# Issuing the five loads of the node features ahead of ScalarE's search

## The chip, the cores and the metric

The kernel runs on one core of a Trainium2 chip. A core has TensorE (PE), VectorE (DVE), ScalarE (ACT), GpSimd (POOL), SyncE (SP) and 16 DMA engines that they share. Each of the engines runs its own list of instructions in order, and they meet only at semaphores. The metric is the device time of one execution in microseconds (us), taken as the median of three runs.

## The reference

A graph of N = 6250 nodes with 128 features and E = 206250 edges (src, dst), sorted by dst. The core of what is computed:

```
h  = relu(layernorm(x))
g  = relu(segment_sum(norm * (h @ W1)[src], dst) + b1)
g  = relu(segment_sum(norm * (g @ W2)[src], dst) + b2)
x  = x + (h + g) / 2
h  = relu(layernorm(x))
agg = segment_sum(edge_attr_64, dst)              # 206250 x 64 -> 6250 x 64
x  = x + mlp(concat(h, agg, u[0]))                # 256 -> 256 -> 256 -> 128
```

where norm is 1/sqrt(deg[src] * deg[dst]).

## The kernel before

The program is a row of stages, each a block that all engines leave together. The first one, the setup, ends at about 285 us of the profile and is the only one that the change touches. After it the kernel builds a dense adjacency matrix and multiplies with it (the first layer), and then runs the second layer and the MLP over the stored matrix.

In the setup four things run side by side.

**The sums of the edge attributes** (agg). The edges are cut into 54 units of 3840 edges, in nine turns of six (TURNS, AU). For each unit SP loads the attributes into one of six buffers (`load_unit`, L368, 960 KB; every sixth unit in two DMAs), DVE builds a one-hot operand from `relT` (`make_hot`, L455), PE runs 30 matmuls, which the trace has as 60 records (`sum_unit`, L743), and DVE adds the result into agg (`add_unit`, L469). SP loads unit n+6 only when unit n has been summed. DVE is two units ahead with the operand. For the first two turns (12 units) DVE runs a plain loop. Then it waits for `s_x` >= 80, that is for all five loads of the node features, and goes on with units between which other small work is placed (m = 0, 1, ...): for m = 0 to 6 the statistics of the layernorm on `h`, at m = 15 a wait for the loaded edge indices, at m = 17 a wait for the end of ScalarE's search.

**What the sums need first.** `relT` is the transposed list of targets. PE transposes it in four pieces (L772), and ACT copies each from PSUM (L654). PE may fill a third piece only after ACT has copied the first. Only then can DVE build the first operand, and PE sum the first unit.

**ScalarE's search** for the first edge of each of the 6272 node slots. `count_rows(b)`, for b = 0 to 6, compares the heads of 1375 blocks of edges with seven columns of targets (L627, seven instructions), and then tells POOL which blocks to fetch. POOL fetches them with seven indirect DMAs (L420), and `recount_rows(b)` counts inside of them (L642). `count_rows` starts when the four pieces of `relT` are copied.

**The node features.** `h` (6250 x 128, float32) is loaded by ACT in five DMAs: four of 12 tiles each (`load_nodes_part`, L620, 768 KB, rows of 512 bytes) and the last 106 rows (L663, 53 KB). The four stand behind count_rows(0) to (3), the last behind the fourth, and behind that the four loads of the edge indices (L667, L669).

ACT's list starts with waits for the first small loads of SP and for DVE's memset of h's last tile (`s_pad`), then come the loads of W1 and b1 (L649, L651), the copies of relT (L654), and the search. A DMA is issued by its engine as one instruction of the list, and what stands behind it waits until the issue is done.

Of the kernel before, what the change touches and what calls it, by code (L numbers as in the profile page):

```python
# [25 lines left out]
P = 128  # L26
N, F = 6250, 128
E = 206250
HI = -(-N // P)
NP = HI * P  # L30
TAIL = N - (HI - 1) * P
# [57 lines left out]
def build(nc, x, src, dst, attr, W1, b1, W2, b2, u, w1, c1, w2, c2, w3, c3, out):  # L89
    with ExitStack() as top:  # L90
        def sb(name, shape, dt, ctx=top):
            return ctx.enter_context(nc.sbuf_tensor(name, shape, dt))
# [4 lines left out]
        def sem(name, ctx=top):  # L97
            return ctx.enter_context(nc.semaphore(name))
# [118 lines left out]
        h = sb("h", [P, HI, F], F32, operand_ctx)  # L217


        with ExitStack() as ph:  # L220
# [88 lines left out]
            s_x = sem("s_x1", ph)  # L309
# [308 lines left out]
            def _(act):  # L618
                def load_nodes_part(a, b):
                    act.dma_start(h[:, a:b, :], x[a * P:b * P, :].rearrange("(c p) f -> p c f", p=P)).then_inc(s_x, 16)  # L620

                def count_rows(b):

                    for k in range(b * SB, (b + 1) * SB):
                        if k >= CR:
                            act.wait_ge(s_counted, k - CR + 1)
                        nc.scalar.activation(cmp[:, k % CR, :], heads_b[:, :], ACT.Sign, bias=tgt[:, k:k + 1], scale=-1.0,  # L627
                                             accum_out=sign[:, k:k + 1]).then_inc(s_counted, 1)
                    act.wait_ge(s_counted, (b + 1) * SB)
                    ks = slice(b * SB, (b + 1) * SB)  # L630
                    nc.scalar.activation(row_i[:, ks], sign[:, ks], ACT.Relu, bias=half[:, :], scale=0.5
                                         ).then_inc(s_rows_i, 1)
                    nc.scalar.activation(cnt[:, ks], sign[:, ks], ACT.Relu, bias=half[:, :], scale=0.5
                                         ).then_inc(s_row_f, 1)

                def recount_rows(b):

                    act.wait_ge(s_rows[b], 16 * SB)
                    for k in range(b * SB, (b + 1) * SB):
                        if k >= CR:  # L640
                            act.wait_ge(s_recounted, k - CR + 1)
                        nc.scalar.activation(again[:, k % CR, :], rows[:, k % (RB * SB), :], ACT.Sign,  # L642
                                             bias=tgt[:, k:k + 1], scale=-1.0, accum_out=sign2[:, k:k + 1]
                                             ).then_inc(s_recounted, 1)
# [4 lines left out]
                act.dma_start(W1_sb[:, :], W1).then_inc(s_w, 16)  # L649
                with nc.allow_non_contiguous_dma(reason="a bias, one element per partition"):  # L650
                    act.dma_start(b1_sb[:, :], b1.rearrange("(p a) -> p a", a=1)).then_inc(s_w, 16)  # L651
                for f, (t, c, n) in enumerate(AFILL):
                    act.wait_ge(s_aturned, f + 1)
                    nc.scalar.copy(relT[:, t:AT:2, c:c + n].rearrange("p q c -> p c q"),  # L654
                                   tp[:, f % 2, 0:n * AH].rearrange("p (c q) -> p c q", q=AH)
                                   ).then_inc(s_akept, 1)
                act.wait_ge(s_heads_b, 2)
                for b in range(HI // SB):
                    count_rows(b)
                    if b < 4:  # L660
                        load_nodes_part(b * 12, b * 12 + 12)
                    if b == 3:
                        act.dma_start(h[0:TAIL, HI - 1, :], x[(HI - 1) * P:N, :]).then_inc(s_x, 16)  # L663
                        act.wait_ge(s_arel, 2)
                        act.wait_ge(s_heads_p, -(-NSR // 512))
                        for to, of in ((dst_i, dst), (src_i, src)):
                            act.dma_start(to[:, 0:EC], of[0:P * EC].rearrange("(p c) -> p c", p=P)).then_inc(s_edges, 16)  # L667
                            with nc.allow_non_contiguous_dma(reason="the last edges, one per partition"):
                                act.dma_start(to[0:ET, EC:EC + 1], of[P * EC:E].rearrange("(p c) -> p c", c=1)  # L669
                                              ).then_inc(s_edges, 16)  # L670
                    if b >= 2:
                        recount_rows(b - 2)
# [990 lines left out]
```

## Time and profile before

| | |
|---|---|
| device time, median of 3 runs | 1203.99 us (1203.61 to 1205.3) |
| span of the profiled execution | 1226.5 us |
| time of the profiled execution beyond its span | not given |
| setup stage in the profile | 0 to 285.4 us |
| PE, DVE, ACT, POOL busy, share of the span | 89%, 59%, 49%, 22% |

The profiled execution's span alone is 22.5 us longer than the median of the timed runs. The busy shares are means over all stages. For this change only the first 285 us matter. There PE is mostly busy with the sums, and the idle stretches of PE lie at 51 to 126 us and at 254 to 290 us.

### The profile page before, as it was taken

Reading aid. Unit: us, or ns where it says so; the run is one execution under the profiler, and the core shown is the slowest. Engines: PE = TensorE matmul, PEld = TensorE weight load, DVE = VectorE, ACT = ScalarE, POOL = GpSimd, SP = SyncE. Lnnn points to the kernel's source line nnn. Section 1 sums busy time; section 2 is a strip of 40 time slices with the busy share of each in tenths; the row PEclk is TensorE's granted clock in tenths of the full one; section 3 lists DMA queues with packets and bytes.
Section 4 is the critical chain, followed back from the end, with each engine's and each line's share of the span. In section 5 each row is a group of like instructions: output and inputs, shape, how many; then the busy total and the mean of one; then the engine's idle time right before and its main releaser. Section 6 shows DMA issues by size and latency. Waiting matters only on the chain. (4 is left out here: it accounts for less than half of the span.)

```text
span 1226.5 us, 29959 instructions
## 1 busy us (share of the span) xinstructions
PE 1087.3 (89%) x9678; PEld 713.1 (58%) x9679; DVE 721.1 (59%) x1190; ACT 603.0 (49%) x1353; POOL 273.8 (22%) x195
## 2 busy tenths in 40 slices
PE   4777999985799999999999995479999999999995
PEld 3766998984666666666666652244444444444442
DVE  4433876644999999999999935612333332223323
ACT  3989125613788888888888842401122211221222
POOL 3745000435594222222232003100000000000000
PEclk9977999986799999999999997779999999999997
DMA  6975789840356555555555569967677777777710
GB/s 221 312 246 170 251 273 331 282 137 17 116 185 204 189 193 192 193 192 193 192 193 192 192 202 282 337 196 237 216 233 237 230 233 246 240 237 246 245 42 17
DMA packets 227114, 255.86 MB, mean 209 GB/s; under 512 B 14106, under 2 KB 192399, under 8 KB 226920
## 3 DMA queue, kind: packets, MB, share of 16 engines
q1 hardware_dynamic: 112244, 147.77, 37.8%
q10 hardware_dynamic: 109828, 96.49, 24.4%
q0 software_dynamic: 4976, 10.71, 2.8%
q8 instruction: 42, 0.69, 0.2%
q14 instruction: 24, 0.20, 0.0%
HBM read 164.95 MB, written 90.00 MB: 208 GB/s over the span
## 5 line engine op out<-in xcount | busy, mean ns | idle before, releaser
L977 ACT CAST adj_all<-win_p 128x392 f32 x784 | 340.2, 499 | 55.2 <-issue 33.2
L1027 PEld LDWEIGHTS win_p<-adj_all,st 128*128 128x128 f16 x3136 | 214.4, 101 | 145.6 <-ACT adj_all L977 30.4
L1027 PE MATMUL win_p<-adj_all,st 128*128 128x98 f16 x3136 | 255.7, 212 | 23.9 <-ACT adj_all L977 17.3
L926 DVE TENSOR_TENSOR st<-iota_lo,code 128x2048 f16 x196 | 243.4, 1242 | 15.9 <-ACT code L966 8.1
L1589 PE MATMUL dense_p_b<-adj_all,g_hi 128*128 128x512 f16 (+1 forms) x637 | 231.3, 371 | 18.4 <-issue 18.0
L743 PE MATMUL agg_p<-ahot,arows 128*64 128x64 f32 x3240 | 216.7, 232 | 32.4 <-issue 24.3
L1042 PE MATMUL dense_p<-adj_all,g_hi 128*128 128x448 f16 x686 | 240.6, 351 | 1.4 <-DVE total L937 0.7
L1042 PE MATMUL dense_p<-adj_all,g_lo 128*128 128x448 f16 x686 | 241.2, 352 | 0.0
L743 PEld LDWEIGHTS agg_p<-ahot,arows 128*64 128x64 f32 x3240 | 209.5, 147 | 39.9 <-issue 38.9
L1589 PE MATMUL dense_p_b<-adj_all,g_lo 128*128 128x512 f16 (+1 forms) x637 | 231.1, 371 | 0.0
L926 DVE TENSOR_TENSOR adj_all<-iota_mv,code 128x1568 f16 x196 | 192.1, 980 | 0.0
L1589 PEld LDWEIGHTS dense_p_b<-adj_all,g_hi 128*128 128x128 f16 x637 | 63.4, 100 | 97.7 <-issue 38.1
L1589 PEld LDWEIGHTS dense_p_b<-adj_all,g_lo 128*128 128x128 f16 x637 | 63.5, 100 | 74.8 <-issue 15.4
L1489 ACT ACTIVATE z<-zz_p,c_sb 128x512 f32<-128x512 f32 (+1 forms) x52 | 34.2, 662 | 145.3 <-PE zz_p L1551 83.8
L469 DVE TENSOR_TENSOR agg<-agg,agg_p 64x44 f32 x162 | 31.3, 193 | 119.7 <-PE agg_p L743 64.4
L1365 POOL DMA_DIRECT2D out_dram<-xt x12 | 9.1, 760 | 373.3 <-DVE xt L1446 373.3
L1439 DVE SCALAR_TENSOR_TENSOR a<-z 128x512 f32<-128x512 f32 (+1 forms) x52 | 34.3, 661 | 93.9 <-ACT z L1489 93.9
L174 POOL CAST start_i<-start 112x2 int32 (+1 forms) x16 | 55.2, 3449 | 147.3 <-PE code_p L1015 147.2
L455 DVE TENSOR_TENSOR ahot<-iota_w,relT 128x1320 f32<-128x1320 f32 x54 | 84.6, 1573 | 2.8 <-issue 2.2
L1042 PEld LDWEIGHTS dense_p<-adj_all,g_hi 128*128 128x128 f16 x686 | 67.2, 98 | 7.8 <-issue 1.9
L627 ACT ACTIVATE cmp<-heads_b,tgt 128x1375 f16<-128x1375 int16 x49 | 69.8, 1427 | 0.0
L1042 PEld LDWEIGHTS dense_p<-adj_all,g_lo 128*128 128x128 f16 x686 | 65.9, 96 | 4.4
(189 smaller groups left out, 883.4 us busy)
## 6 DMA issues: line engine op xcount, KB each, us to landing
adj_d<-adj_all ACTq DMA_DIRECT2D x14, 5488.0 KB, 19.5
adj_all<-adj_d SPq DMA_DIRECT2D x11, 6272.0 KB, 23.5
arows<-in_edge_attr_dram SPq DMA_DIRECT2D x45, 960.0 KB
adj_all<-adj_d ACTq DMA_DIRECT2D x1, 6272.0 KB, 35.3
disb<-dis_d SPq DMA_DIRECT2D x24, 256.0 KB, 5.3
arows<-in_edge_attr_dram SPq DMA_DIRECT2D x9, 640.0 KB
h<-in_x_dram ACTq DMA_DIRECT2D x4, 768.0 KB
hT_d<-hT ACTq DMA_DIRECT2D x12, 256.0 KB, 5.7
```

The source lines that it names most:

```text
L174: nc.gpsimd.tensor_copy(start_i[:, h, :], start[:, bass.ds(i * 4 + 2 * h, 2)]).then_inc(indices, 1)
L455: nc.vector.tensor_tensor(hot[:, k % AS, 0:AQ * AC * AW].rearrange("p (e n) -> p e n", n=AW), iota_w[:, :].unsqueeze(1).to_broadcast([P, A ...
L469: nc.vector.tensor_tensor(agg[:, bass.ds(at[q], AW)], agg[:, bass.ds(at[q], AW)], agg_p[0:EF, k % AS, q * EF:q * EF + AW], ALU.add).then_i ...
L627: nc.scalar.activation(cmp[:, k % CR, :], heads_b[:, :], ACT.Sign, bias=tgt[:, k:k + 1], scale=-1.0, accum_out=sign[:, k:k + 1]).then_inc( ...
L743: ins = nc.tensor.matmul(agg_p[0:EF, k % AS, q * EF:(q + 1) * EF], arows[:, k, q, c, :], hot[:, k % AS, e:e + EF], start=(c == 0), stop=(c ...
L926: ins = nc.vector.tensor_tensor(hot[:, bass.ds((b * BG + j) % 2, 1), u, :, :] .rearrange("p a w (n t) -> p (a w) n t", t=2), iota[:, :].re ...
L977: nc.scalar.copy(adj[:, bass.ds(b % 2, 1), :, bass.ds(j * GN + k * WN, WN)] .rearrange("p b h d -> p (b h) d"), win_p[:, k % 4, 0:WP * MV] ...
L1027: ins = nc.tensor.matmul(win_p[:, k % 4, 0:WP * MV] .rearrange("p (h c t) -> p h c t", c=WP, t=PN)[:, :, c, :], st[:, odd, k // UW, pair, ...
L1042: ins = nc.tensor.matmul(dense_p[:, half, 0:BN], g[:, c, :], adj[:, half, c, :], start=(c == 0 and g is g_hi), stop=(c == HI - 1 and g is ...
L1439: nc.vector.scalar_tensor_tensor(out=a[:, q, 0:w], in0=z[:, q, 0:w], scalar=SLOPE, in1=z[:, q, 0:w], op0=ALU.mult, op1=ALU.max).then_inc(a ...
L1489: nc.scalar.activation(z[:, q, 0:w], zz_p[:, q, 0:w], ACT.Identity, bias=bias[:, q:q + 1]).then_inc(z_ready, 1)
L1589: ins = nc.tensor.matmul(dense_p[:, h, 0:n * P], g[:, k, :], adj_in[:, h, k, 0:n * P], start=(k == 0 and g is g_hi), stop=(k == HI - 1 and ...
```

## The change

The five loads of `h` move on ACT's list from between the parts of the search to the place behind the loads of W1 and b1, ahead of the first copy of relT. They write the same tiles and raise the same semaphore. Nothing else changes; no wait is added or removed.

```diff
                     act.dma_start(b1_sb[:, :], b1.rearrange("(p a) -> p a", a=1)).then_inc(s_w, 16)
+                for b in range(4):
+                    load_nodes_part(b * 12, b * 12 + 12)
+                act.dma_start(h[0:TAIL, HI - 1, :], x[(HI - 1) * P:N, :]).then_inc(s_x, 16)
                 for f, (t, c, n) in enumerate(AFILL):
                     act.wait_ge(s_aturned, f + 1)
                     nc.scalar.copy(relT[:, t:AT:2, c:c + n].rearrange("p q c -> p c q"),
...
                 act.wait_ge(s_heads_b, 2)
                 for b in range(HI // SB):
                     count_rows(b)
-                    if b < 4:
-                        load_nodes_part(b * 12, b * 12 + 12)
                     if b == 3:
-                        act.dma_start(h[0:TAIL, HI - 1, :], x[(HI - 1) * P:N, :]).then_inc(s_x, 16)
                         act.wait_ge(s_arel, 2)
                         act.wait_ge(s_heads_p, -(-NSR // 512))
```

## Rows read from the trace of the kernel before

**Rows 1.** The page: span, and busy time and share of each engine.
```profile
span 1226.5 us, 29959 instructions
PE 1087.3 (89%) x9678; PEld 713.1 (58%) x9679; DVE 721.1 (59%) x1190; ACT 603.0 (49%) x1353; POOL 273.8 (22%) x195
```
**Rows 2.** Stretches of the setup: busy time (records) by engine, PEclk, DMA share, GB/s.
```profile
12.00:24.00 12.00, 8.34 (x28) 4.74 (x28) 5.19 (x11) 5.09 (x6) 0.30 (x2) 1.00 0.86 288
24.00:51.00 27.00, 24.93 (x400) 24.75 (x401) 16.25 (x27) 26.93 (x41) 13.97 (x10) 1.00 0.94 322
51.00:67.00 16.00, 5.18 (x34) 3.57 (x32) 0.80 (x1) 15.69 (x35) 10.77 (x12) 0.66 0.74 234
126.00:254.00 128.00, 125.19 (x2012) 121.90 (x2010) 86.59 (x251) 53.04 (x139) 18.76 (x14) 0.99 0.89 291
36.00:39.00 3.00, 3.00 (x55) 3.00 (x54) 1.83 (x5) 3.00 (x5) 2.69 (x2) 1.00 1.01 302
```
**Rows 3.** Timeline of ACT, 12 to 25 us: start us, us, engine, line, operation.
```profile
12.69 0.41 ACTq L649 DMA_DIRECT2D W_sb<-in_L_gnn_W_dram  x1
13.14 0.45 ACTq L651 DMA_DIRECT2D b_sb<-in_L_gnn_b_dram  x1
13.62 1.28 ACT L654 ACT_TABLE_LOAD   x1 [13.62 <-DMA heads_i<-in_dst_dram]
19.62 1.82 ACT L654 COPY relT<-tp 128x486 f32<-128x486 f32 x2 [4.72 <-PE tp L772]
23.60 1.43 ACT L627 ACTIVATE cmp<-heads_b,tgt 128x1375 f16<-128x1375 int16 x1
```
**Rows 4.** Timeline of PE and DVE, the first unit and the last.
```profile
25.96 25.46 PE L743 MATMUL agg_p<-ahot,arows 128*64 128x64 f32 x404 [3.17 <-DVE ahot L455]
24.01 4.42 DVE L455 TENSOR_TENSOR ahot<-iota_w,relT 128x1320 f32<-128x1320 f32 x3
31.12 0.85 DVE L469 TENSOR_TENSOR agg<-agg,agg_p 64x44 f32 x3 [2.69 <-PE agg_p L743]
283.22 0.84 DVE L469 TENSOR_TENSOR agg<-agg,agg_p 64x44 f32 x3 [2.25 <-PE agg_p L743]
```
**Rows 5.** Timeline of ACT at the loads of h and behind the fourth.
```profile
33.70 0.39 ACTq L620 DMA_DIRECT2D h<-in_x_dram  x1
...
68.51 0.40 ACTq L620 DMA_DIRECT2D h<-in_x_dram  x1
68.71 0.28 ACT L633 ACTIVATE cnt<-sign,half 128x7 f32<-128x7 f32 x1
68.94 0.94 ACTq L663 DMA_DIRECT2D h<-in_x_dram  x1
69.98 3.27 ACTq L667 DMA_DIRECT2D dst_i<-in_dst_dram  x1
73.28 0.44 ACTq L669 DMA_DIRECT2D dst_i<-in_dst_dram  x1
...
74.72 0.42 ACT L642 ACTIVATE again<-rows,tgt 128x150 f16<-128x150 int32 x1 [5.73 <-issue]
```
**Rows 6.** Timeline of SP's own queue, the sixth unit's load.
```profile
17.19 2.04 SPq L368 DMA_DIRECT2D arows<-in_edge_attr_dram  x1
```
**Rows 7.** Timeline of DVE from the sixth unit to the first statistics.
```profile
50.27 1.53 DVE L455 TENSOR_TENSOR ahot<-iota_w,relT 128x1320 f32<-128x1320 f32 x1 [0.50 <-issue]
67.83 0.85 DVE L469 TENSOR_TENSOR agg<-agg,agg_p 64x44 f32 x3 [16.03 <-remote]
107.30 0.52 DVE L469 TENSOR_TENSOR agg<-agg,agg_p 64x44 f32 x2 [6.09 <-remote]
```
**Rows 8.** POOL's indirect fetches, one line of the source, 0 to 140 us.
```profile
L420 POOL DMA_INDIRECT rows<-in_dst_dram,row_i x49: 942/946/2329, 34.3 to 122.9; - x49
```

## The prediction

> **What bounds the kernel now.** I read the page first, then the setup in stretches, then the timelines of ACT, SP, DVE and PE in it. The page says PE 89% busy [rows 1], but the change can act only on the setup, so the stretches matter more. From 24 to 51 us and from 126 to 254 us PE is busy 92% and 98% of the time; between them PE has a hole: 51 to 67 us has only 34 matmul records and 5.18 us of work [rows 2]. The sums of the edge attributes are the chain of the setup. The first unit starts at 25.96 us, its result is added at 31.12 us, and the last is added at 283.22 us, two microseconds before the stage ends [rows 4]. At full clock a unit takes about 3.5 us: 60 records at 2012 records in 125.19 us is 3.7 us, and some records carry other work [rows 2]. What starts this chain is on ACT: the first copy of relT at 19.62 us, two by two up to 23.84 us, then DVE's first operand at 24.01 us, then PE [rows 3, 4]. ACT is idle from 14.90 us (the end of the table load) to 19.62 us, waiting 4.72 us for PE's transposes [rows 3]. So the chain is: relT copies on ACT, first operand, 54 units. A delay of the first copy beyond 19.62 us is a delay of the setup's end, since no later stretch has room for it: the 128 us from 126 to 254 us are full.
>
> **What the change moves.** Five issues on ACT's queue. Where they stood, a lone load of h costs ACT about 0.39 us of issue that hides beside its own small activations (33.70, and 68.51 us) [rows 5]. Taken away there: next to nothing for the first three. Behind the fourth, the last load takes 0.94 us, and the next issue, dst_i, takes 3.27 us; ACT's next activation has 5.73 us of idle before it [rows 5]. Without the 768 KB just ahead, dst_i should be issued in about 0.4 us, so ACT's search gets about 4 us back there. That is not on the chain: the search feeds DVE only at m = 17, which is unit 29. At 3.5 us a unit that comes at 31.12 + 29 x 3.5 = 133 us at the earliest, while POOL's last fetch starts at 122.9 us [rows 8]. The 4 us count zero, and if the search were late instead, they would be the first to be felt.
>
> Where they stand now, two costs are possible.
>
> First, the issues alone: four at 0.39 us and one at 0.94 us are 2.5 us from 13.6 us on, until 16.1 us. If the table load then follows, 1.28 us, ACT is free at 17.4 us and the copy is due at 19.62 us. By this the move costs nothing.
>
> Second, the wait inside an issue. An issue is cheap only if little is queued ahead. The rows show it twice. With one 768 KB load and one small one ahead, the third issue was through at 73.25 us, 4.74 us after the first began at 68.51 us [rows 5]. SP's sixth unit, with four or five units of 960 KB ahead, took 2.04 us where the line's usual is about 0.4 us [rows 6]. Here four loads of 768 KB go one behind the other. I read the rows so: an issue can be put behind one that is being worked on, and a third waits until the first is out of the way. Then the first load goes at 13.6 us, the second at once, the third when the first is through, at 13.6 + 4.74 = 18.3 us, the fourth at 23.1 us, and the last one at 27.8 us. With 0.5 us for its own issue and 1.28 us for the table load behind it [rows 3], ACT is free for the first copy at 29.6 us. That is 10.0 us after 19.62 us.
>
> The bounds of this cost. Below: the issues don't wait, 0 us. If each load takes only its bytes at the rate of a stretch that has such a load in it (786 KB at 302 GB/s, 2.6 us [rows 2]), the last is accepted at 13.6 + 7.8 = 21.4 us and the copy is at 23.2 us, 3.6 us late. Above: all that is queued must move first, on both queues. SP's six units are 5.9 MB, at the 288 to 322 GB/s of these stretches about 19 us [rows 2]; the 3.2 MB of h at 302 GB/s are 10.6 us more. From about 12.5 us on that ends near 42 us; the last issue is accepted a little ahead of it, so the copy comes near 40 us, 20 us late. I take the middle one, +10.0 us, since it uses the only row in which the same load stands ahead on the same queue.
>
> On sharing there is a rule to weigh. The stretch from 36 to 39 us, in which the first load of h and the attributes are both in flight, ran at 302 GB/s with the DMA engines full [rows 2]. The Trainium skill, DMA: Bandwidth & Descriptors, section "Queues, rings and completion order", says that each DMA engine goes round the queues that have work, packet by packet. By that rule h would be slowed by the attributes beside it until these are in, and ACT would be held nearer to the upper bound; in order of issue it would be nearer to the middle. No row before settles it.
>
> **What is credited.** DVE waits for all of h after unit 11. In the profiled execution this costs nothing: the next add is at 107.30 us, long after the loads [rows 7]. But that execution is 22.5 us longer than the timed median of 1203.99 us [rows 1], and PE's holes are where it could be longer. Without any hole unit 11 is added at 31.12 + 11 x 3.5 = 69.6 us, and h is in at about 74 us at the earliest (the fourth load is issued at 68.51 us, dst_i goes through at 73.25 us) [rows 4, 5]. So the move can save 0 to 4.5 us there; I take 1 us. Then h's traffic leaves the time in which POOL fetches with 21 indirect DMAs and PE starves (34 to 66 us) [rows 2, 7, 8]. I take 1 us for this and keep 0 to 8.
>
> **The sum.** +10.0 - 1 - 1 = +8 us. The profile would go from 1226.5 to about 1234.5 us; the same difference on the timed median gives 1212 us.
>
> **Rivals.**
> - *The holes shrink and ACT isn't held: faster.* The loads of h are then issued for free, and PE's hole at 51 to 67 us, in which 34 records did what takes 2 us [rows 2], loses half of its 14 us because nothing but the fetches is in the way. With the 1 us at the wait for h: 1204 - 7 - 1 = 1196 us. For it: the hole lies where two of the loads fly. Against it: DVE's later 6.09 us gap before 107.30 us lies behind all of them [rows 7]. It decides if ACT's first copy stays below 22 us.
> - *The move is hidden on both sides.* The issues take 0.4 us each, or the waits fit up to 20 us; the holes have another cause. 1204, at most 2 us off.
> - *Full queue.* ACT is held until nearly all that was queued is in: +19 us less 1 us, 1222 us. The row for it is SP's 2.04 us [rows 6]: issues wait on both queues when these are full. It would also hold SP's units, but PE needs them only later.
>
> **How the numbers follow.** Held by some 3 to 14 us (forecast, 1206 to 1216): 0.60. Full queue: 0.12. Hidden: 0.13. Faster: 0.15. About 0.2% (2.4 us) is what a measurement of this kernel can tell from no change. Slower is the forecast and the full queue, less a little of the forecast's lower end that falls within 0.2%: 0.70. Same: 0.14. Faster: 0.16. The range leaves out half of the full queue's chance and a part of the faster rival's: 1198 to 1219 us. The likeliest case alone has 1206 to 1216.
>
> **What would show it.** In the changed profile: the issues of the third to fifth load of h on ACT at 2 us or more each; the first copy of relT near 30 us, not 19.6 us, and PE's first unit near 36 us; the first six units' loads in by then, so that PE isn't starved in units 0 to 5; dst_i issued in 0.4 us; the last unit added near 291 us; the stages behind it unchanged in length. The forecast is wrong if the first copy stays below 22 us, or if the hole behind 51 us becomes much shorter, or if the setup's end moves by another amount than the first copy.

## The result, and the profile after

| | before | after |
|---|---|---|
| median of 4 runs each, us | 1203.8 (1203.41 to 1205.3) | 1209.7 (1208.65 to 1211.84) |
| ratio, 95% interval | | 1.0057 [1.0043, 1.007] |
| span of the profiled execution, us | 1200.4 (a second one, used here) | 1207.0 |

The change makes the kernel 5.9 us slower, or 6.9 us by the ratio. The forecast was 1212.0.

The profile before the prediction was one long execution (1226.5 us [rows 1]). A second profile of the same kernel, e0_before, has a span of 1200.4 us and was itself timed at 1202.12 us, among the other runs. So after is compared with that one, not with the first. First its span, then its stretches (busy us and records of PE, PEld, DVE, ACT, POOL, then PEclk, DMA share, GB/s).

```profile
span 1200.4 us, 29959 instructions
```
```profile
24.00:51.00 27.00, 25.63 (x399) 25.57 (x400) 15.63 (x27) 26.94 (x41) 14.24 (x11) 1.00 0.94 323
51.00:67.00 16.00, 16.00 (x278) 16.00 (x277) 9.48 (x19) 15.69 (x35) 12.95 (x11) 1.00 1.05 366
76.00:91.00 15.00, 0.99 (x18) 0.88 (x16) 1.53 (x1) 6.71 (x19) 1.07 (x2) 0.68 1.03 359
```

The hole at 51 to 67 us [rows 2] isn't there: PE is busy all of the 16 us. There is another one at 76 to 91 us. Its timelines of PE, DVE and ACT say whose it is:

```profile
25.37 51.59 PE L743 MATMUL agg_p<-ahot,arows 128*64 128x64 f32 x840 [3.17 <-DVE ahot L455]
90.97 9.19 PE L743 MATMUL agg_p<-ahot,arows 128*64 128x64 f32 x123 [14.01 <-DVE ahot L455]
...
89.05 1.53 DVE L455 TENSOR_TENSOR ahot<-iota_w,relT 128x1320 f32<-128x1320 f32 x1 [18.08 <-DMA h<-in_x_dram]
...
68.34 6.01 ACTq L663 DMA_DIRECT2D h<-in_x_dram  x1
74.44 7.79 ACTq L667 DMA_DIRECT2D dst_i<-in_dst_dram  x1
84.29 0.42 ACT L642 ACTIVATE again<-rows,tgt 128x150 f16<-128x150 int32 x1 [15.88 <-issue]
```

DVE waits 18.08 us for the node features and PE 14.01 us behind it; at the same time ACT is idle for 15.88 us behind the fourth load, in which it issues the last load of h (6.01 us), dst_i (7.79 us) and three short ones. In the first profile the second cost was 5.73 us and the first wasn't there [rows 5, 7]. Now the kernel after: its span, a stretch, and ACT's timeline, then the source line of the four large loads (least, median and longest of one in ns).

```profile
span 1207.0 us, 29959 instructions
```
```profile
24.00:51.00 27.00, 7.46 (x71) 7.16 (x72) 5.30 (x8) 12.61 (x16) 0.00 (x0) 1.00 0.71 222
```
```profile
13.52 23.01 ACTq L620 DMA_DIRECT2D h<-in_x_dram  x4
36.56 1.22 ACTq L654 DMA_DIRECT2D h<-in_x_dram  x1
39.10 1.82 ACT L657 COPY relT<-tp 128x486 f32<-128x486 f32 x2
```
```profile
L620 ACTq DMA_DIRECT2D h<-in_x_dram x4: 455/5229/12011, 13.5 to 30.0; - x4
```

ACT does nothing but issue from 13.52 to 37.8 us. The first copy of relT comes at 39.10 us, against 19.62 us in the first profile [rows 3] and 19.03 us in the second: 20.1 us late. From 24 to 51 us PE has 71 records instead of 399. The first load's issue took 0.46 us and the second's ended at 17.97 us; the third, from 18.0 to 30.0 us, is the 12.0 us in the last row.

What it got back, on DVE, ACT and PE:

```profile
45.41 14.78 PE L743 MATMUL agg_p<-ahot,arows 128*64 128x64 f32 x213 [3.14 <-DVE ahot L455]
...
94.62 1.44 DVE L520 BATCH_NORM_STATS2 stats<-h 128x6 f32<-128x128 f32 x7
...
87.54 0.37 ACTq L667 DMA_DIRECT2D dst_i<-in_dst_dram  x1
89.56 0.42 ACT L642 ACTIVATE again<-rows,tgt 128x150 f16<-128x150 int32 x1 [1.59 <-issue]
```

PE starts 20.0 us later, but DVE's first statistics follow without a wait for h, and ACT's idle time behind the fourth load (which has moved; at dst_i from here on) falls from 15.88 to 1.59 us. Where the two meet, in the kernel after and then in e0_before:

```profile
147.60 0.25 ACT L677 ACTIVATE root_x<-var_x 128x49 f32<-128x49 f32 x1
147.88 0.47 DVE L166 RECIPROCAL rstd_x<-root_x 128x49 f32<-128x49 f32 x1 [4.39 <-ACT root_x L677]
151.29 1.11 PE L758 MATMUL tp<-ident,h 128*128 128x128 f32 x4 [5.29 <-ACT h L691]
263.22 0.84 DVE L469 TENSOR_TENSOR agg<-agg,agg_p 64x44 f32 x3 [2.66 <-PE agg_p L743]
```
```profile
142.72 0.24 ACT L677 ACTIVATE root_x<-var_x 128x49 f32<-128x49 f32 x1
143.00 0.47 DVE L166 RECIPROCAL rstd_x<-root_x 128x49 f32<-128x49 f32 x1 [2.03 <-ACT root_x L677]
146.41 1.12 PE L758 MATMUL tp<-ident,h 128*128 128x128 f32 x4 [2.92 <-ACT h L691]
257.15 0.84 DVE L469 TENSOR_TENSOR agg<-agg,agg_p 64x44 f32 x3 [2.66 <-PE agg_p L743]
```

ACT computes the roots for the layernorm (L677) only behind its whole search. DVE turns them into rstd, ACT normalises h with that (L691), and PE transposes h (L758) between two units. So the search on ACT and the sums on PE and DVE are two chains that join at this transposition. It starts 4.9 us later in after, the last unit is added 6.1 us later, the span is 6.6 us longer. What adds the 1.2 us between the first two isn't shown.

The place of this one row gives the span of every kernel tried, and of the long first profile too:

| kernel | first transposition of h, us | span, us | difference |
|---|---|---|---|
| before, the first profile | 171.47 | 1226.5 | 1055.0 |
| e0_before | 146.41 | 1200.4 | 1054.0 |
| after | 151.29 | 1207.0 | 1055.7 |
| e1_after_copies | 151.05 | 1207.5 | 1056.5 |
| e2_one_issue | 132.79 | 1187.4 | 1054.6 |
| e3_hold_only | 159.92 | 1218.0 | 1058.1 |
| e4_two_ahead | 144.26 | 1201.7 | 1057.4 |
| e5_late_wait | 145.21 | 1200.1 | 1054.9 |
| e6_sp_queue | 134.07 | 1189.4 | 1055.3 |
| e7_large_first | 145.21 | 1201.5 | 1056.3 |
| e8_late_wait_early_root | 148.51 | 1202.5 | 1054.0 |
| e9_one_issue_early_root | 127.36 | 1181.6 | 1054.2 |
| e10_after_early_root | 147.25 | 1204.3 | 1057.1 |
| e11_one_issue_old_place | 134.15 | 1190.2 | 1056.1 |

What lies behind it takes 1054 to 1058 us in all of them; the long execution lost its time ahead of it. So each experiment is read by what moves this row.

### The profile page after: what moved, and what is told of

Same layout as the page of the kernel before. It is cut to its first block and busy times, and to the rows that moved or that the text cites. A ratio compares the mean times of both kernels' runs of the same rounds, so it can differ in the third digit from the quotient of the medians.

```text
span 1207.0 us, 29959 instructions
## 1 busy us (share of the span) xinstructions
PE 1069.6 (89%) x9678; PEld 700.3 (58%) x9679; DVE 721.1 (60%) x1190; ACT 603.2 (50%) x1353; POOL 286.0 (24%) x195
## 5 line engine op out<-in xcount | busy, mean ns | idle before, releaser
L743 PE MATMUL agg_p<-ahot,arows 128*64 128x64 f32 x3240 | 198.6, 226 | 7.8 <-DVE ahot L455 7.8
L743 PEld LDWEIGHTS agg_p<-ahot,arows 128*64 128x64 f32 x3240 | 196.5, 142 | 10.4 <-issue 9.9
L420 POOL DMA_INDIRECT rows<-in_dst_dram,row_i x49 | 65.0, 1326 | 62.2 <-ACT row_i L631 48.8
```

What stands on the lines that cost most here:

```text
L420: nc.gpsimd.indirect_dma_start(out=rows[:, k % (RB * SB), :], out_offset=None, in_=dst.rearrange("(r c) -> r c", c=SR), in_offset=bass.Ind ...
L743: ins = nc.tensor.matmul(agg_p[0:EF, k % AS, q * EF:(q + 1) * EF], arows[:, k, q, c, :], hot[:, k % AS, e:e + EF], start=(c == 0), stop=(c ...
```

## The experiments

Diffs are against the kernel before, or against the changed kernel where that is said. Each ratio is against the kernel before on the same chip. A profile can lie a few us off its kernel's median: the profiled executions of e4 and e8 were 4.5 and 3.7 us above theirs.

**e0_before: the kernel before once more.** 1202.12 us; its rows are above. Expected were a span of about 1202 us, no hole from 26 to 69 us, both right, and a wait of 2 to 6 us for h, which was 18.08.

**e3_hold_only: the delay without the loads.** ACT is kept busy ahead of the first copy with 21 small copies, each waited for.

```diff
...
+                for f in range(21):
+                    nc.scalar.copy(gap[0:AH, 0:6 * F], adst[:, 0, 0:6 * F]).then_inc(s_hold, 1)
+                    act.wait_ge(s_hold, f + 1)
                 for f, (t, c, n) in enumerate(AFILL):
```

> The kernel before with ScalarE kept busy by 21 copies ahead of its first copy of relT; the loads of h stay where they were. It makes only the delay of the changed kernel (first copy at 39.1 instead of 19.6 us). Theory: the whole delay comes through to the end, so the time is 1204 plus the delay that its trace shows, about 1223 us for a delay of 19 us; the changed kernel then gains some 13 us elsewhere. Rival: the setup has slack behind the first copy, and the time is 1207 to 1212 us like the changed kernel's, with nothing gained elsewhere.

Measured: 1217.73 us, ratio 1.0119 [1.0091, 1.0147]. The first copy is at 32.59 us, 13.6 us later than in e0_before, and the kernel is 14.3 us (by the ratio) to 15.0 us slower. DVE still waits 17.86 us for h. A delay of the first copy costs its whole length when the loads and the search are delayed with it. So the 20.1 us of the changed kernel would have made about 1224 us, and something gave back 14 us.

**e1_after_copies: the loads behind the copies, ahead of the search.** Against the changed kernel, the five loads stand behind the loop over AFILL.

```diff
-                for b in range(4):
-                    load_nodes_part(b * 12, b * 12 + 12)
-                act.dma_start(h[0:TAIL, HI - 1, :], x[(HI - 1) * P:N, :]).then_inc(s_x, 16)
                 for f, (t, c, n) in enumerate(AFILL):
...
+                for b in range(4):
+                    load_nodes_part(b * 12, b * 12 + 12)
+                act.dma_start(h[0:TAIL, HI - 1, :], x[(HI - 1) * P:N, :]).then_inc(s_x, 16)
                 act.wait_ge(s_heads_b, 2)
```

> The five loads behind the four copies of relT, ahead of the search. ScalarE can then hold up only its search, not the first sum. Theory (the changed kernel lost 19.5 us at the first copy and got 13 back by loads that are in early): 1192 to 1196 us, first copy at 19.6 us. Rival (the search is what ends the setup, and is held now): no better than the changed kernel, 1205 to 1212 us.

Measured: 1207.33 us, ratio 1.0035 [1.0019, 1.0051]. Its ACT and DVE timelines:

```profile
23.62 15.48 ACTq L620 DMA_DIRECT2D h<-in_x_dram  x3
46.70 1.44 ACT L627 ACTIVATE cmp<-heads_b,tgt 128x1375 f16<-128x1375 int16 x1 [22.22 <-issue]
...
147.64 0.47 DVE L166 RECIPROCAL rstd_x<-root_x 128x49 f32<-128x49 f32 x1 [23.48 <-ACT root_x L677]
```

The copies are nearly at their old place (20.25 us), PE's first unit starts at 26.57 us (25.37 us in e0_before), DVE doesn't wait for h, and yet the kernel is slower. The 22.22 us that the search lost come out as 23.48 us of waiting at the root. So the search on ACT is a chain of its own that can set the time.

**e2_one_issue: one large load.** Against the changed kernel, the small load first and then all 48 tiles as one DMA, at the new place. DVE's wait counts two loads in place of five.

```diff
-                dve.wait_ge(s_x, 80)
+                dve.wait_ge(s_x, 32)
...
-                for b in range(4):
-                    load_nodes_part(b * 12, b * 12 + 12)
                 act.dma_start(h[0:TAIL, HI - 1, :], x[(HI - 1) * P:N, :]).then_inc(s_x, 16)
+                load_nodes_part(0, HI - 1)
```

> The changed kernel with two issues in place of five at the same place: the small load of the last rows first, then one of 48 tiles. Nothing stands behind the large one on ScalarE's queue until the edge indices. Theory (a third issue waits for the first to be through, and a lone large one waits for nothing): both issues take under 1 us, the first copy is at 19.6 us again, time 1190 to 1196 us. Rival (an issue takes as long as the queue is full, however it is cut): the issue of 48 tiles takes 15 us or more, time 1205 to 1212 us.

Measured: 1188.49 us, ratio 0.9875 [0.9847, 0.9903].

```profile
12.91 0.55 ACTq L652 DMA_DIRECT2D h<-in_x_dram  x1
13.69 0.87 ACTq L620 DMA_DIRECT2D h<-in_x_dram  x1
19.03 1.82 ACT L656 COPY relT<-tp 128x486 f32<-128x486 f32 x2 [3.16 <-PE tp L771]
...
69.28 0.42 ACT L642 ACTIVATE again<-rows,tgt 128x150 f16<-128x150 int32 x1 [1.39 <-issue]
...
129.38 0.47 DVE L166 RECIPROCAL rstd_x<-root_x 128x49 f32<-128x49 f32 x1 [5.43 <-ACT root_x L676]
```

The same bytes at the same place, and ACT is held for 0.87 us instead of 23. All three costs are gone: the late copy, the wait for h, the idle time at dst_i. It is 15 us faster than before by its ratio, 1.5 us under its expected range, and beats both kernels. But it changes more than the number of issues. The packets in the stretch from 22 to 34 us (queue 1 is SP's with the attributes, queue 10 is ACT's), in the kernel after and then here:

```profile
q1 hardware_dynamic: 1506, 3.71, 84.1%
q10 hardware_dynamic: 1507, 0.76, 21.7%
```
```profile
q1 hardware_dynamic: 906, 2.21, 55.3%
q10 hardware_dynamic: 908, 1.86, 49.9%
```

The columns are packets, MB and share of the engines' time. In both kernels the queues share one packet to one, and a packet of h is 512 bytes in the first (0.76 MB in 1507; a few are smaller) and 2048 bytes in the second. So the one DMA also moves 2.4 times as many bytes in the same 12 us.

**e7_large_first: the same two loads in the other order.**

> As the kernel with the small load first and one of 48 tiles behind it, in the other order: the large one first, the small one behind it. Theory (an issue waits for what stands ahead of it on its queue, bytes count and not the number of issues): the second issue is held until most of the large one is through, near 36 us, and the time is like the changed kernel's, 1205 to 1212 us. Rival (only a third issue waits): both issues short, 1187 to 1191 us.

Measured: 1203.09 us, ratio 0.9992 [0.9974, 1.001]. ACT's timeline:

```profile
13.24 0.86 ACTq L620 DMA_DIRECT2D h<-in_x_dram  x1
14.13 17.50 ACTq L653 DMA_DIRECT2D h<-in_x_dram  x1
31.66 1.28 ACT L656 ACT_TABLE_LOAD   x1 [18.45 <-issue]
```

The 3.1 MB are issued in 0.86 us, the 53 KB behind them in 17.50 us, and the first copy is at 32.95 us. The hold is the theory's; the time is 2 us below its range. It isn't the size of a DMA that holds its issuer but what is in flight ahead of it on its queue. The order of two lines is worth 14 us (0.9992 against 0.9875).

**e4_two_ahead: only the first two loads moved.** Loads 0 and 1 ahead of the copies, 2, 3 and the small one at their old places.

> Two of the four large loads ahead of the copies of relT, the other two and the last rows where they were. In the changed kernel the second issue took 3.96 us, the third 12.0 us. Theory: ScalarE is then free at about 19 us with its table load done, the first copy is at most 0.5 us late; DVE's wait for h gets shorter by the traffic that is already done, from 18 to some 10 us, so 1195 to 1199 us. Rival (any large load ahead holds ScalarE until the six units are in): first copy near 30 us, 1205 us or more.

Measured: 1198.89 us, ratio 0.996 [0.9939, 0.998].

```profile
13.99 7.12 ACTq L620 DMA_DIRECT2D h<-in_x_dram  x2
22.44 1.83 ACT L656 COPY relT<-tp 128x486 f32<-128x486 f32 x2
...
89.02 1.53 DVE L455 TENSOR_TENSOR ahot<-iota_w,relT 128x1320 f32<-128x1320 f32 x1 [15.56 <-DMA h<-in_x_dram]
```

The second issue is held for 6.6 us, the copy is 3.4 us late, and the wait for h falls by only 2.5 us, since the last two loads are where they were. The time lies in the theory's range, but not for its reasons: it had at most 0.5 us for the copy and some 8 us at the wait. It is 5.5 us faster by the medians, 4.8 by the ratio; in its profiled execution, above the median, ACT's idle time at dst_i is 7.45 us and the transposition comes 2.2 us earlier than in e0_before. That the gain is ACT's is likely by this, not shown.

**e6_sp_queue: the five loads on SP's queue, behind the first six units.** Against the kernel before; ACT's five loads are taken out:

```diff
-                with sp.Fori(0, TURNS - 1) as i:
+                with sp.Fori(0, 1) as i:
+                    for k in range(AU):
+                        load_unit(0, i, k)
+                sp.wait_ge(s_pad, 1)
+                for b in range(4):
+                    sp.dma_start(h[:, b * 12:b * 12 + 12, :],
+                                 x[b * 12 * P:(b * 12 + 12) * P, :].rearrange("(c p) f -> p c f", p=P)).then_inc(s_x, 16)
+                sp.dma_start(h[0:TAIL, HI - 1, :], x[(HI - 1) * P:N, :]).then_inc(s_x, 16)
+                with sp.Fori(1, TURNS - 1) as i:
...
-                    if b < 4:
-                        load_nodes_part(b * 12, b * 12 + 12)
                     if b == 3:
-                        act.dma_start(h[0:TAIL, HI - 1, :], x[(HI - 1) * P:N, :]).then_inc(s_x, 16)
```

> The five loads on SP's queue, behind the loads of the first six units, none on ScalarE's. On one queue they come in order, so h moves alone from about 30 to 42 us. Theory: ScalarE isn't held, DVE's wait for h is gone, SP can issue unit 6 only when the loads are accepted, at about 38 us, which is in time for 48 us: 1187 to 1191 us. Rival (unit 6 comes late and PE starves from 48 us on): 1193 to 1200 us.

Measured: 1191.67 us, ratio 0.9891 [0.9855, 0.9927].

```profile
17.76 17.43 SPq L377 DMA_DIRECT2D h<-in_x_dram  x4
...
130.66 0.47 DVE L166 RECIPROCAL rstd_x<-root_x 128x49 f32<-128x49 f32 x1 [6.98 <-ACT root_x L682]
```

SP is now held for 17.43 us, by the same DMAs in their old packets of 512 bytes, but nothing that is needed soon stands behind it. ACT's first copy is at 20.23 us and DVE doesn't wait for h. So the gain needs neither one DMA nor large packets: it needs that no engine on a chain is held, and that h is in early.

**e5_late_wait: the kernel before, DVE's wait for h four units later.**

```diff
-                dve.wait_ge(s_x, 80)
...
+                    if m == 4:
+                        dve.wait_ge(s_x, 80)
+                    if 4 <= m < 4 + HI // SB:
...
```

> The kernel before with DVE's wait for h and the statistics on it four units later (m = 4 to 10, the end of the statistics at m = 11); no DMA moves. Theory: the 14.2 us in which PE stood still at the wait is what the changed kernel got back, and h is in at about 89 us, when unit 16 is done: PE doesn't stand still there, 1188 to 1192 us. Rival (the wait only moves, or what comes behind is later by the same amount): 1200 to 1204 us.

Measured: 1203.64 us, ratio 1.000 [0.9983, 1.0017].

```profile
93.39 1.45 DVE L521 BATCH_NORM_STATS2 stats<-h 128x6 f32<-128x128 f32 x7 [5.25 <-DMA h<-in_x_dram]
...
141.80 0.47 DVE L166 RECIPROCAL rstd_x<-root_x 128x49 f32<-128x49 f32 x1 [11.72 <-ACT root_x L678]
```

13 us less at one wait, 10 us more at the next, and PE waits 14.43 us for ACT's normalised h at the transposition. Taking away PE's 14 us alone is worth nothing in the kernel before, because ACT's chain, with its 15.7 us at dst_i, ends at the same place.

**e8_late_wait_early_root: e5, and ACT's root ahead of its last count.** This was meant to cut both chains.

```diff
                 for b in range(HI // SB - 2, HI // SB):
-                    recount_rows(b)
+                recount_rows(HI // SB - 2)
                 act.wait_ge(s_var, 1)
                 nc.scalar.activation(root[:, :], var[:, :], ACT.Sqrt).then_inc(s_root, 1)
+                recount_rows(HI // SB - 1)
```

> The kernel before with both waits moved: VectorE's wait for the node features and its statistics stand four units later (as in e4... the run e5_late_wait, ratio 1.000, where VectorE then waited 11.72 us for ScalarE's root and rstd started at 141.80 us), and ScalarE's activation for the root is issued ahead of the last count of its search instead of behind the whole search. Theory (two chains meet at rstd: TensorE and VectorE with their 14.2 us stand at the features, and ScalarE with its held dst_i and search): with both cut, the 11.72 us wait falls to under 5 and rstd starts at 130 to 135 us; the span lies 1057 to 1061 us behind rstd's start as in the nine profiles so far, so the time is 1188 to 1197 us. Rival (the wait is only handed on to VectorE's next wait for ScalarE, the one for the recounted places at the unit m = 17): rstd early, but VectorE idle there by about as much, and 1200 to 1204 us.

Measured: 1200.53 us, ratio 0.9969 [0.9957, 0.9982]. Neither theory put the wait where it went:

```profile
136.15 0.47 DVE L166 RECIPROCAL rstd_x<-root_x 128x49 f32<-128x49 f32 x1 [1.35 <-ACT root_x L676]
...
146.82 3.17 ACT L691 ACTIVATE h<-h,shift_x,rstd_x 128x128 f32<-128x128 f32 x8
...
148.51 1.12 PE L758 MATMUL tp<-ident,h 128*128 128x128 f32 x4 [12.99 <-ACT h L691]
```

rstd comes early, but what PE needs is the normalised h, and ACT does that only behind its last count, ahead of which it waits 7.86 us for POOL's last fetch. The experiment had moved the wrong end of the chain. It is why the table above goes by the transposition and not by rstd (here the span lies 1066 us behind rstd, in the others 1057 to 1062). The time is 3 us below e5's, with intervals that barely lie apart. The profiled execution, 3.7 us above the median, had ACT idle for 20.27 us at dst_i where e5 had 15.71, so this hold is not the same in every execution.

**e10_after_early_root: the changed kernel with that same edit.**

> The changed kernel (1209.7 us, rstd at 147.88 us behind a wait of 4.39 us for the root) with ScalarE's activation for the root ahead of its last count. Theory (in the changed kernel both chains end within 5 us of each other, ScalarE's last): the wait of 4.39 us goes, the time falls by 3 to 5 us to 1204.5 to 1207, and no further, since TensorE and VectorE are late by the first copy. Rival (ScalarE's lateness is handed on to the wait for the recounted places): 1208 to 1211. If ScalarE's chain alone held the kernel: under 1200.

Measured: 1205.29 us, ratio 1.0004 [0.9988, 1.0021].

```profile
147.25 1.11 PE L757 MATMUL tp<-ident,h 128*128 128x128 f32 x4 [2.66 <-ACT h L690]
```

4.4 us less than the changed kernel by the medians, 6 by the ratios. In the profile the transposition comes 4.0 us earlier, 0.8 us of it by an earlier first copy (38.33 us). So the wait of 4.39 us for the root was on the changed kernel's path, and of the loss, the part beyond what PE and DVE lost is ACT's search. The time is level with the kernel before, but that one waits for the root too (2.03 us in e0_before), and e8 against e5 suggests some 3 us for this edit there. The kernel before with this edit alone was not run, so what the change costs beside it stays open.

**e9_one_issue_early_root: e2 with that edit.**

> e2_one_issue (1188.49 us, rstd at 129.38 us after a wait of 5.4 us for ScalarE's root) with ScalarE's activation for the root ahead of its last count. Theory (the wait for the root is what is left of ScalarE's chain): the wait falls from 5.4 to under 1 us and the time by 3 to 5 us, to 1183 to 1186. Rival (the two changes of activation table that the earlier root costs, about 1.3 us each, and the wait for the recounted places behind it take it back): 1187 to 1190.

Measured: 1185.02 us, ratio 0.9844 [0.982, 0.9868], the lowest median of the study; its interval overlaps e2's.

```profile
127.36 0.66 PE L756 MATMUL tp<-ident,h 128*128 128x128 f32 x4 [1.27 <-ACT h L689]
```

DVE doesn't wait for the root, and PE has 1.27 us of idle before the transposition, where e2 has 6.33.

**e11_one_issue_old_place: one large load where the loads stood before.**

```diff
-                dve.wait_ge(s_x, 80)
+                dve.wait_ge(s_x, 32)
...
-                    if b < 4:
-                        load_nodes_part(b * 12, b * 12 + 12)
-                    if b == 3:
+                    if b == 0:
                         act.dma_start(h[0:TAIL, HI - 1, :], x[(HI - 1) * P:N, :]).then_inc(s_x, 16)
+                        load_nodes_part(0, HI - 1)
+                    if b == 3:
```

> The kernel before with the first 48 tiles of the node features as one load (the last 106 rows ahead of it), at the old place: both behind the first part of ScalarE's search, at about 33 us. In e2_one_issue, where this load stood ahead of the search, it went in packets of 2048 bytes instead of 512 and moved 0.62 MB in 4 us beside the attributes, so all 3.1 MB took some 20 to 25 us. Theory (the gain of e2_one_issue is from making the loads one and not from where they stand): issued at 33 us, the features are in by 53 to 62 us, ahead of 71 us where VectorE first needs them; VectorE's wait for them is 0, the four loads of edge indices behind them are issued in under 0.5 us each with ScalarE idle under 2 us there, ScalarE's first copy of relT is at 19 to 20 us, and the time is 1186 to 1190 us as with e2_one_issue. Rival (the place is worth something too): the load is still in flight at 65 us or more, or holds the issue of the edge indices by 5 us or more, and the time is 1193 to 1200 us.

Measured: 1191.08 us, ratio 0.9908 [0.9883, 0.9933].

```profile
34.79 0.86 ACTq L620 DMA_DIRECT2D h<-in_x_dram  x1
...
71.50 0.42 ACT L642 ACTIVATE again<-rows,tgt 128x150 f16<-128x150 int32 x1 [1.40 <-issue]
```

DVE doesn't wait for h, ACT isn't held. Most of e2's gain comes without moving anything: 11 us by the ratio here, 15 there. The time lies between the two expectations. Whether the place is worth the rest stays open: the intervals overlap, and ACT's first copy was 1 us later here (19.99 us) for no reason in the edit.

## Why the prediction was right, and where it wasn't

The sign, the range and the size held, by two errors that nearly cancel, and that is luck: the hold was forecast at +10 us and was +20.1, the credits at -2 us and were -14.

**ACT is held ahead of the first copy: right. By 10.0 us: wrong, it was 20.1.** The step that failed is "a third waits until the first is out of the way", with 4.74 us for a load. The third issue alone took 12.0 us. A load took 4.74 us in the first profile with little beside it; ahead of the search SP's six units were in flight. The packets of the two queues went one to one from 22 to 34 us, 1506 and 1507, nearly all with 2560 bytes in the one and 512 in the other, so h had a sixth of the bytes (0.76 of 4.47 MB, 63 GB/s). The upper bound, by which all that was queued on both queues must move first, was the right size: 20 us, with the traffic ending near 42 us, as it does in the profile after (11 GB/s from 42 to 44 us). The rule weighed there (the Trainium skill, DMA: Bandwidth & Descriptors, section "Queues, rings and completion order": each DMA engine goes round its queues packet by packet) agrees with this trace, and by it the upper bound should have been the forecast of this term.

**Credit of 1 us at DVE's wait for h, at most 4.5: wrong, it was 14.** The features were taken to be in at 74 us, by a profile in which PE's holes had thinned the traffic: 234 GB/s from 51 to 67 us [rows 2], against 366 in e0_before. There DVE goes on at 89.05 us. The same sharing holds back the loads at their old place; the packets of SP's and ACT's queue from 68 to 82 us in e0_before, and PE in the first 4 us behind its hole:

```profile
q1 hardware_dynamic: 1480, 3.61, 72.5%
q10 hardware_dynamic: 1466, 0.74, 18.2%
```
```profile
91.00:95.00 4.00, 4.00 (x38) 4.00 (x39) 3.40 (x12) 4.00 (x7) 0.00 (x0) 0.50 0.08 31
```

On PE it is the 14.01 us hole, some 2 us of slower matmuls behind it (38 records at a granted clock of 0.50, the lower of its two levels; the next 4 us have 71 at 1.00) and a smaller hole of 1.3 us later. This is why e3, the delay alone, lost 14 to 15 us for 13.6, and the change only 6 for 20.

**"The 4 us count zero": wrong.** ACT's idle time at dst_i, with the last load of h ahead of it, fell by 14.3 us, and it is on a chain. The text looked at DVE's wait at m = 17 and missed the one at m = 14, for the root that stands behind the whole search, and what hangs on it: L691 and PE's transposition. "If the search were late instead, they would be the first to be felt" is what e1 shows. ACT's chain lost 20.1 and got back 14.3; at the root 4.9 us are left, and PE waits for them.

**Less traffic in PE's hole, 1 us:** that hole is in one execution only. e0_before has 11 of POOL's fetches in the same stretch and no hole, so they alone don't make it; its cause is open.

**The sum.** +20.1 on both chains, about -17 on PE's and DVE's (PE is done with the unit ahead of the transposition at 151.29 - 5.29 = 146.0 us, against 146.41 - 2.92 = 143.5), -15 on ACT's. The later one decides: +4.9 at the transposition, +6.1 at the last unit, +5.9 in the medians. The forecast had +10 - 2.

**What would show it.** Issues of the third to fifth load at 2 us or more: third and fourth yes (12.0, 6.5), the last 1.22. First copy near 30 us and first unit near 36: no, 39.1 and 45.4. Units 0 to 5 not starved: yes, PE runs without a gap from 45.41 us. dst_i in 0.4 us: yes, 0.37. Last unit added near 291 us: no, 263.2, since it was counted from the long execution. Stages behind unchanged: yes, within 2 us.

**What would show it wrong.** One of the three signs came: the setup's end was to move as far as the first copy, and the last unit moved by 6.1 us, the copy by 20.1. The number held; "A delay of the first copy beyond 19.62 us is a delay of the setup's end" did not hold for this change, since the same move shortened two waits behind it. The hole behind 51 us is gone as well, but in e0_before too, so that sign says nothing of the change.

**Rivals.** *Full queue* had the hold right (+19) and the time wrong (1222), by the credits. *Hidden* and *faster* fall with the hold. A faster version is there, but by another edit: one DMA (e2), or another queue (e6).

## What to carry to other kernels

An issue is not free because the ones in the trace are: here it took from 0.4 to 17.5 us, by what was in flight ahead of it on its queue. So put small loads first and the bulk last, as few DMAs as possible, on an engine that has nothing urgent behind them. Before calling a gain or a delay off the path, list every wait for that engine's list, and follow each to the bottleneck engine; two chains within a few us of each other hide each other's costs, and cutting one shows nothing. And look at a profile's span beside the median before using its holes: 22 us too many are a different execution.

## What the runs showed of the hardware that was not expected

- Issuing one load of 6144 rows of 512 bytes takes 0.86 to 0.88 us; a load of 106 rows behind it takes 17.50 us (e7). Four of 1536 rows in a row take 0.46, 4.0, 12.0 and 6.5 us on ACT and 17.43 us together on SP (e6). What exactly is full while the engine waits, these runs don't tell: the small load in e7 waited until most of the large one had moved (some 2.3 of 3.15 MB by 31.6 us, with the attributes beside it).
- The load of 48 tiles went in 2048-byte packets, the loads of 12 tiles in 512-byte ones, from the same rows into the same tiles. Beside the attributes that is 155 GB/s (1.86 MB in 12 us) against 63. What decides the size isn't shown.
